# VectorE's token sums over four head pairs, and a context network's fp32 matmuls one to a step

## What was changed

The eight sums of a sample stand at steps 20 and 52 of the pairs 1, 2, 3 and 4, in place of steps 12, 15, 29, 31, 45, 47, 60 and 62 of pair 1. The 32 fp32 matmuls of `gc1` are 32 stages at the steps 26 to 53 of the last pair: one at a step, two at steps 26, 33, 40 and 47. The bank is taken at the first and given back after the last.

```diff
-            if j == 1:
-                for c, i in enumerate((12, 15, 29, 31, 45, 47, 60, 62)):
-                    side.setdefault(i, []).append(("gcsum", s, c))
+            if 1 <= j < 5:
+                for c, i in enumerate((20, 52)):
+                    side.setdefault(i, []).append(("gcsum", s, 2 * (j - 1) + c))
...
-                side.setdefault(40, []).append(("gc1", s))
+                for n in range(32):
+                    side.setdefault(26 + 28 * n // 32, []).append(("gc1", s, n))
...
             elif kind == "gc1":
-                (s,) = key
-                bank, n = at(kind, *key)
-                pe.wait_ge(sem["wsm_ld"], 16 * 4)
-                pe.wait_ge(sem["gcsum_done"], CK * (s + 1))
-                pe.wait_ge(sem["gw1_ld"], 16 * (s + 1))
-                free(bank, n)
-                for ob in range(4):
-                    for k in range(CK):
-                        mm = pe.matmul(pw(bank)[:, ob:ob + 1], gw1[:, k * 512 + ob * 128:k * 512 + (ob + 1) * 128], gcv[:, k:k + 1],
-                                       start=(k == 0), stop=(k == CK - 1))
-                mm.then_inc(sem[f"{bank}_full"], 1)
+                s, m = key
+                ob, k = divmod(m, CK)
+                bank, n = at(kind, s, 0)
+                if m == 0:
+                    pe.wait_ge(sem["wsm_ld"], 16 * 4)
+                    pe.wait_ge(sem["gcsum_done"], CK * (s + 1))
+                    pe.wait_ge(sem["gw1_ld"], 16 * (s + 1))
+                    free(bank, n)
+                mm = pe.matmul(pw(bank)[:, ob:ob + 1], gw1[:, k * 512 + ob * 128:k * 512 + (ob + 1) * 128], gcv[:, k:k + 1],
+                               start=(k == 0), stop=(k == CK - 1))
+                if m == 4 * CK - 1:
+                    mm.then_inc(sem[f"{bank}_full"], 1)
```

More of the change, by code:

```diff
@@ L164, in attention @@
                         o.add(*st, bank=f"u{st[1] % 2}")
-                    elif st[0] == "gc1":
+                    elif st[0] == "gc1" and st[2] == 0:
                         o.add(*st, bank=o.wbank())
@@ L775, in act_program @@
                 (s,) = key
-                b, k = at("gc1", s)
+                b, k = at("gc1", s, 0)
                 act.wait_ge(sem[f"{b}_free"], k)
@@ L967, in dve_program @@
                 v.reduce_sum(gcv[:, c:c + 1], xn[:, c * S:(c + 1) * S], axis=AX.X).then_inc(sem["gcsum_done"], 1)
-            elif kind == "gc1":
-                (s,) = key
-                bank, n = at(kind, *key)
+            elif kind == "gc1" and key[1] == 4 * CK - 1:
+                s, _ = key
+                bank, n = at(kind, s, 0)
                 v.wait_ge(sem[f"{bank}_full"], n)
```

## What the kernel has to compute

```python
xn = _layernorm(x, axis=-1)
# attention
scores = einsum('bhsd,bhtd->bhst', q_embed, k_embed) / D ** 0.5
out = einsum('bhst,bhtd->bhsd', softmax(scores), v)
# feed-forward part, x here is xn
global_context = x.mean(axis=1, keepdims=True)
gf = _global_net(global_context, gc_w1, gc_b1, gc_w2, gc_b2, gc_w3, gc_b3)
out = x
for _ in range(NUM_CYCLES):
    tf = _coupling_net(out, ...)
    combined = 0.7 * gf + 0.3 * tf
    coupling = BASE_COUPLING + adaptive_range * (combined - 0.5) * 2.0
    out = out + coupling * _twist(out)
# result: x + attention(xn) @ wo.T + feed-forward(xn)
```

## Baseline

| what | us |
|---|---|
| median of 3 runs | 1964.97 (1961.88 to 2139.91) |
| span of the profiled execution, slowest core | 1959.7 |
| all eight cores, span | 1949.7 to 1959.7, granted clock 0.980 to 0.983 |
| TensorE matmul busy | 1740.6 (89%) |
| ScalarE busy | 1506.8 (77%) |
| VectorE busy | 761.6 (39%) |
| ScalarE exponentials (`pt`), x1024 | 1002.6, mean 1.026 |
| share of the chain that ended last: PE, ACT, issue, DVE | 53%, 25%, 10%, 9% |

### Its profile

How to read it: one execution, slowest core, us unless ns; L and a number is a source line. 1 busy time by engine, 2 the same in 40 slices (tenths; PEclk the granted TensorE clock), 3 DMA queues, 4 the chain that set the end, 5 groups by cost and what they waited for, 6 DMA issues and landing times.

```text
span 1959.7 us, 41796 instructions; the slowest of 8 cores (1949.7 to 1959.7 us)
## 1 busy us (share of the span) xinstructions
PE 1740.6 (89%) x15156; PEld 919.4 (47%) x15156; DVE 761.6 (39%) x1381; ACT 1506.8 (77%) x1936; POOL 18.9 (1%) x38
## 2 busy tenths in 40 slices
PE   5898899988888998999799989999898889899995
PEld 3455555545445544444345545555445464344442
DVE  6534543343321024545562254333232201335454
ACT  5698899999999645655458989999999975554643
POOL 0000000000000000000000000000000000000000
PEclk9999999999999899999899999999999989999998
DMA  8300011111007001222521000000000340011112
GB/s 245 60 3 11 13 34 34 44 34 44 2 2 152 33 22 44 77 97 76 140 97 34 12 2 12 12 2 12 12 2 2 68 85 23 1 37 61 64 66 97
DMA packets 21794, 91.46 MB, mean 47 GB/s; under 512 B 2656, under 2 KB 2912, under 8 KB 20064
## 3 DMA queue, kind: packets, MB, share of 16 engines
q1 hardware_dynamic: 17280, 65.07, 10.1%
q0 software_dynamic: 4320, 23.73, 7.2%
HBM read 95.73 MB, written 16.78 MB: 57 GB/s over the span
## 4 chain that ended last, share of the span: by engine, by line
PE 53%; ACT 25%; issue 10%; DVE 9%; DMA 2%; ACTq 1%; DVEq 0%; SPq 0%
ACT pt L773 17%; PE ps_s L557 15%; PE ps_w L652 8%; PE ps_w L539 7%; PE ps_pv L576 6%; PE ps_w L637 6%; PE ps_w L525 4%; PE ps_s L694 3%; ACT mag L762 2%; PE ps_w L664 2%; ACT etmp L752 1%; PE ps_w L604 1%; DMA lx<-x 1%; DVE yt L1089 1%; PE ps_w L593 1%
## 5 line engine op out<-in xcount | busy, mean ns | idle before, releaser
L773 ACT ACTIVATE pt<-ps_s 128x1024 bf16<-128x1024 f32 x1024 | 1002.6, 1026 | 71.2 <-PE ps_s L557 57.0
L557 PE MATMUL ps_s<-qe,ke 128*128 128x512 bf16 x2048 | 615.0, 382 | 88.5 <-ACT pt L773 75.9
L576 PEld LDWEIGHTS ps_pv<-V,pt 128*128 128x128 bf16 x8192 | 387.3, 98 | 264.8 <-issue 30.3
L576 PE MATMUL ps_pv<-V,pt 128*128 128x65 bf16 x8192 | 419.7, 194 | 13.0 <-DVE att L956 10.7
L539 PE MATMUL ps_w<-xn,wqk 128*128 128x512 bf16 x1024 | 320.9, 381 | 6.7 <-ACT etmp L752 3.7
L557 PEld LDWEIGHTS ps_s<-qe,ke 128*128 128x128 bf16 x2048 | 155.3, 97 | 252.6 <-issue 200.7
L812 ACT ACTIVATE h<-ps_w,sm 128x512 bf16<-128x512 f32 x144 | 99.0, 689 | 172.1 <-PE ps_w L652 94.9
L637 PE MATMUL ps_w<-xn,w1t 128*128 128x512 bf16 x768 | 181.6, 379 | 11.6 <-ACT ub L797 8.2
L936 DVE TENSOR_TENSOR ke<-mag,TcK 64x1024 bf16<-64x1024 bf16 x64 | 43.9, 685 | 268.5 <-ACT mag L762 267.9
L525 PE MATMUL ps_w<-wvt,xn 128*128 128x512 bf16 x512 | 142.5, 385 | 1.2 <-ACT V L744 1.0
L694 PE MATMUL ps_s<-woT,ai 128*128 128x512 bf16 x512 | 120.7, 387 | 16.0 <-DVE yt L1098 16.0
(11 more groups left out here) (131 smaller groups left out, 1346.5 us busy)
## 6 DMA issues: line engine op xcount, KB each, us to landing
ut<-x SPq DMA_DIRECT2D x32, 512.0 KB, 3.6
xt<-x SPq DMA_DIRECT2D x32, 512.0 KB, 3.7
out<-yt SPq DMA_DIRECT2D x32, 512.0 KB, 3.4
lx<-x SPq DMA_DIRECT2D x16, 512.0 KB, 7.8
wqk<-wqk POOLq DMA_DIRECT2D x16, 512.0 KB, 6.0
wvt<-wv POOLq DMA_DIRECT2D x4, 1024.0 KB, 11.1
w1t<-cnw POOLq DMA_DIRECT2D x2, 2048.0 KB, 20.6
gw<-gcw SPq DMA_DIRECT2D x2, 2048.0 KB, 22.8
```

Of the source, the lines that this page charges most:

```text
L557: mm = pe.matmul(ps_s[blk % 2][:, m * 512:(m + 1) * 512], ke[j % 2][hh][:, blk * 128:(blk + 1) * 128], qe[j % 2][hh][:, q0:q0 + 512], star ...
L576: mm = pe.matmul(ps_pv[m][:, t * (D + 1):(t + 1) * (D + 1)], pt[(n - 1) % 3][:, (4 * m + t) * 128:(4 * m + t + 1) * 128], V[j // 4][:, at_ ...
L773: act.activation(pt[(n - 1) % 3][:], ps_s[blk % 2][:], AF.Exp, bias=-8.0, scale=0.125).then_inc(sem["exp_done"], 1)
```

## A guess before measuring

The prediction took ScalarE's exponentials to set attention's pace, 0.96 us a step, with TensorE mattering only where ScalarE waits for it. Its terms summed as 1965 - 15 - 21 + 4 = 1933 us, range 1922 to 1947.

## Measured

New time over old: 0.9823, so faster.

| | before | after |
|---|---|---|
| median, us (6 runs each) | 1963.68 (lowest 1961.82) | 1929.10 (lowest 1925.84) |
| ratio, 95% interval | | 0.9823 (0.9806 to 0.9840) |
| span of the profiled execution, slowest core | 1959.7 | 1923.8 |
| granted clock, by core | 0.980 to 0.983 | 0.988 to 0.990 |
| ScalarE idle before exponentials, until scores came | 57.0 (61 times) | 20.2 (41 times) |

The kernel is 1.8% faster: (1 - 0.9823) x 1963.68 = 34.8 us, with 31.4 to 38.1 us as the interval. Two of the six times of each kernel (2139.91 and 2093.46 before, 2053.15 and 2018.07 after), and one of four of the kernel with only the fp32 matmuls spread (2124.83), are slow runs, with a lower granted clock on one or both dies wherever their cores are on record; the ratios and their intervals leave them out, the medians do not.

The account below looks back on a forecast made before the run.

Parts of the forecast that it names:

- The sums: At two group ends, sums ahead of the divisions emptying PSUM banks make TensorE, then ScalarE wait; moving them saves about 15 us.
- the sums would cost nothing in their new pairs: At steps 20 and 52 of the new pairs, VectorE idles 7 to 10 us, so a 2.3 us sum costs near 0.
- The half clock that the prediction named: After each of the two group-end waits caused by sums, steps follow with TensorE at half clock; counted within the 15 us.
- The fp32 block: The block holds TensorE 9.42 us, ScalarE idles 9.35, slow steps add 0.8; other sample 10.44 plus 0.5; together 21 us.
- the cost of the spread matmuls: Spread fp32 matmuls: 0.29 us a step, TensorE 0.98 against ScalarE 0.96; 1.7 us, allowed 2 us a sample, 4 in all.
- The rival named: Spread fp32 passes overlap with nothing: 0.88 us a matmul, 38 us in all, about 1967 us; no separate chance given.
- The landing of the fp32 weights: Weights land 22.9 us after issue at 596.3, at 619.2; step 26 comes at about 622, so no wait.

## Afterwards

### Why the prediction was right, and which term was too dear

The forecast was 1933 us, 1922 to 1947; measured were 1929.1 us and a ratio of 0.9823 (0.9806 to 0.9840), 34.8 us less.

**Main cause.** In attention ScalarE's exponentials set the pace, and in two places TensorE came too late with the scores that ScalarE needed: at group ends of pair 1, where VectorE's sums stood ahead of the emptying of the PSUM banks, and at the block of 32 fp32 matmuls in the last pair. The change takes both waits away. ScalarE's idle before exponentials until scores came fell from 57.0 to 20.2 us, 36.8 us, and the span of the same executions by 35.9 us. In the mean of the eight cores, with both samples added, 16.1 us were gained in the stretch with pair 1 (first group end of pair 0 to that of pair 2) and 19.7 us in the stretch with the last pair (last group end of pair 6 to that of pair 7). Each part alone: with only the sums moved the kernel is 13.5 us faster (ratio 0.9931, 0.9917 to 0.9946), with only the fp32 matmuls spread 20.2 us (0.9897, 0.9881 to 0.9914).

**The sums.** The prediction said: a sum of 2.3 us stood ahead of the divisions that empty the PSUM banks at a group end, so TensorE and then ScalarE waited, 15 us in both samples. It held in kind and nearly in size: the stretch with pair 1 became 16.1 us shorter in the two samples together. That the kernel with only the sums moved gained 13.5 us (10.6 to 16.3) and not 16 has to do with the fp32 block, which took longer there: the stretch with the last pair grew by 1.7 us. The forecast had no term for that, and in the full change it has no place, as the block is gone. That it is the place that counts was tested: with all eight sums left in pair 1, but listed behind the group ends, the kernel gained 14.1 us (0.9928, 0.9913 to 0.9943), as much as with four pairs. VectorE then ran three sums in a row, 6.66 us, and idled 3.13 us after them. That the sums would cost nothing in their new pairs also held: from the first group end of pair 2 to that of pair 5 it took 216.0 and 215.9 us before, 215.9 and 216.0 after. The half clock that the prediction named was part of this wait: TensorE stood still 2.44 us for the divisions, the granted clock was 0.74 and then 0.50, and two score matmuls took 1.04 us instead of 0.59.

**The fp32 block.** The prediction said: 9.42 us of TensorE with 9.35 us of ScalarE idle, 10.44 in the other sample, and slow steps behind: 21 us. It held: ScalarE's waits of that size are gone, and in the trace with only the sums moved they are still there, at 10.51 and 11.85 us. So the wait at the block isn't one number; over cores and samples it was 9.0 to 10.8 us before and 9.2 to 11.9 us with only the sums moved.

**The term that was mis-sized** is the cost of the spread matmuls. The prediction put two passes at 9.42/64 = 0.147 us each, 0.29 us a step, found 0.98 us of TensorE against 0.96 of ScalarE, and allowed 4 us. A step with one fp32 matmul takes TensorE 0.89 us, so 0.20 us for the matmul, and 0.89 is below 0.966: TensorE keeps up. Beyond the idle at group ends of 0.2 us that stood there anyway, the waits left in the last pair are some 0.5 us in sample 0 (0.53, 0.21 and 0.30 us against 0.2 each) and about as much in sample 1 (0.40 and 0.44), so 1 us in all and not 4. The mean of 0.147 us was a mixture: in the block a pass took 0.112 us from start to start as long as the granted clock was 1.00, and 0.214 us once it had fallen to 0.50. A price taken in part from a stretch at half clock was carried to one at full clock. The forecast expected 21 - 4 = 17 us net from this part; it was 19.7 us by the stretch with the last pair, and 20.2 (16.9 to 23.3) for the kernel with only the fp32 matmuls spread. With 2.7 us more here and 1.1 more from the sums, by the stretches, and a time before of 1963.7 in place of 1965, the sum would have come to 1928 us against 1929.1 measured; the interval is wider than the rest.

The clock fell in the block although TensorE was busy for 2.00 of 2.00 us all through it, with matmuls of one column. The Trainium skill, page "TensorE: Matmul & The Clock Gate", section "What's actually happening", says that the default state is throttled and activity releases the throttle. The trace agrees at the group end in pair 1, where TensorE stood still for 2.44 us and the clock was 0.50 behind it. In the block the profile's busy share alone doesn't tell what the clock will do: the clock was 0.50 over the last 4 us of it with TensorE busy throughout, and 1.00 in all stretches of the last pair after the change.

The rival named, that each fp32 pass would overlap with nothing and cost 0.88 us a matmul, was off by a factor of four: even four matmuls in a row took 0.87 us together. What such clumps cost was measured: with the 32 matmuls four at a step in place of one, the kernel took 1933.87 us, 5.5 us more than the change, with some 0.54 us of ScalarE idle at each of the 16 steps.

The landing of the fp32 weights was put at 3 us before the first use. In the changed kernel they landed 21.9 us after their issue at 585.7, at 607.6, and the first fp32 matmul began at 612.17; none shows a wait.

A load of bf16 weights took 98 ns and one of fp32 weights 190 to 192 ns at full clock. The Trainium skill, page "TensorE: Matmul & The Clock Gate", section "Weight-path perf modes — Fast Weight Load (FWL) and DoubleRow", says that loads of 128 columns that aren't fp32 get a fast mode measured at about twice the speed; the traces agree.

What stays open: how much of the wait of 9 to 12 us the fallen clock made. At 0.112 us a pass 64 passes would be 7.2 us, against 9.42 us in sample 0 and 10.51 us in sample 1 of the trace of before; that is worked out and wasn't run. Why the block took longer once the sums were moved is open too.

### What to carry to other kernels

When one engine sets the pace, look in the queues of the others for long work listed just ahead of a short operation that frees a bank, and list it just behind: where it stands against that operation decides, not how evenly the load is spread. A block of side work on TensorE cost almost nothing here once it was cut into pieces smaller than the slack of one step (0.20 us into 0.28), and cost again at each piece that was larger (0.54 us for 0.87). Take the price of such a piece from records at the clock at which it will run, since a mean over a clock change mixes two prices.

### What the runs showed of the hardware

- A matmul of one fp32 column with 128x128 weights shows as two passes with two weight loads. In a block, a pass took 0.112 us from start to start at a granted clock of 1.00 and 0.214 us at 0.50.
- A block of nothing but such matmuls, 9.4 us long and with TensorE busy all the time, lost the full clock half-way; with the same 32 matmuls between bf16 matmuls of 512 and 65 columns it stayed at 1.00. In groups of four at a step it stayed at 1.00 too (all stretches from 604 to 640 us).
- The same block of 64 passes did not always take the same time: 9.1 to 10.9 us over cores and samples before, 9.2 to 12.0 us with only the sums moved.
- The clock also fell when TensorE stood still: after waits of 0.83 and 2.44 us in pair 1 it was 0.50.
- Changing between fp32 and bf16 weights showed no cost: a single fp32 matmul between bf16 ones added 0.20 us, against 2 x 0.112 = 0.22 us for two passes of a block at full clock.
